# Attention with 30 sum steps on VectorE, the query eviction on ScalarE, a full-size mean matmul, and context three steps behind

## The diff under test

Six things change. VectorE sums 30 steps instead of 28; the first two steps' tiles are added together into ACC, where the first was copied before, and the exponential that reuses either slot waits for this one add. ScalarE evicts the query instead of VectorE, one step after its last matmul. The query matmuls are spread over 24 steps of a window of 32 instead of 20. Rope is one multiply over both halves and one add, at a point eight steps after the last query matmul, instead of two multiplies and an add spread over steps. Context (and the sum matmuls with it) runs in front of scores and three steps behind, with logarithm, inverse and normalisation one step later. The matmul of the mean in the first mixture has 128 equal output rows instead of one.

```diff
 NKEY = 8192
 NST = 32
 NU = 2 * NH
-NDVE = 28
+NDVE = 30
 SLABT = 8
 NSLAB = 64 // SLABT
 ISQ = 1.0 / math.sqrt(128.0)
...
 
 ADDS = []
 for _s, (_, _, _, _n) in enumerate(STEPS):
-    ADDS.append((ADDS[-1] if ADDS else 0) + (1 if _n < NDVE else 0))
-
-Q0, Q1 = 3, 22
+    ADDS.append((ADDS[-1] if ADDS else 0) + (1 if 0 < _n < NDVE else 0))
+
+Q0, Q1 = 4, 27
 QMM = {}
+QEND = {}
 for _w in range(NU - 2):
     _l = [s for s, st in enumerate(STEPS) if st[0] // 32 == _w and Q0 <= st[0] % 32 <= Q1]
     for _k, _s in enumerate(_l):
         QMM[_s] = (_w, DT * _k // len(_l), DT * (_k + 1) // len(_l))
+    QEND[_l[-1]] = _w + 2
 
 
 def build_program():
...
         def pe_second_pass(t):
             t.wait_ge(vLP, 1)
             for k in range(2):
-                t.matmul(half(PA, k)[0:1, :], BSN[:, :], half(LP, k), start=True, stop=False)
-                mm = t.matmul(half(PA, k)[0:1, :], CST[0:1, 2:3], LGS[0:1, k * CH:(k + 1) * CH],
+                t.matmul(half(PA, k), BSN[:, :], half(LP, k), start=True, stop=False)
+                mm = t.matmul(half(PA, k), NROW[:, :], LGS[0:1, k * CH:(k + 1) * CH],
                               start=False, stop=True)
             mm.then_inc(tM2, 1)
             t.wait_ge(aNM, 1)
...
                         t.wait_ge(vXB, i - 2)
                     for k in range(2):
                         t.matmul(half(OB[i % 3], k), bt(i), half(LP, k), start=True, stop=False)
-                        mm = t.matmul(half(OB[i % 3], k), ONES[0:1, :], half(NM, k),
+                        mm = t.matmul(half(OB[i % 3], k), ONES[:, :], half(NM, k),
                                       start=False, stop=True)
                     mm.then_inc(tO, 1)
                 if i >= 2:
...
                 t.wait_ge(dV[2 * n // SLABT], 16 * (h // 4 + 1))
             if n == 0:
                 if U < 2:
-                    t.wait_ge(vQe, U + 1)
+                    t.wait_ge(aQe, U + 1)
                 elif U == 2:
                     t.wait_ge(aLv, 1)
                 else:
...
                               start=(n == 0 and k == 0), stop=(n == NST - 1 and k == 1))
             mm.then_inc(tC, 1)
             if n == NDVE:
-                t.wait_ge(vQe, min(U + 4, NU))
+                t.wait_ge(aQe, min(U + 4, NU))
                 if U > 0:
                     t.wait_ge(aLn, U)
             if n == NST - 1:
...
 
         def pe_attention(t):
             for s in range(NS):
-                pe_scores(t, s)
-                if s >= 2:
-                    pe_ctx(t, s - 2)
+                if s >= 3:
+                    pe_ctx(t, s - 3)
                 if s in QMM:
                     pe_q(t, *QMM[s])
-            for s in (NS - 2, NS - 1):
+                pe_scores(t, s)
+            for s in (NS - 3, NS - 2, NS - 1):
                 t.wait_ge(aP, s + 1)
                 pe_ctx(t, s)
 
...
 
         def ac_second_pass(sc):
             sc.wait_ge(tM2, 1)
-            sc.activation(NM, PA[0:1, :], AF.Copy).then_inc(aNM, 1)
+            sc.activation(NM, PA[:, :], AF.Copy).then_inc(aNM, 1)
             for i in range(DT):
                 sc.wait_ge(vXB, i + 1)
                 if i >= 2:
...
             sc.wait_ge(aLn, U + 1)
             sc.activation(RL[:, :], RL[:, :], AF.Exp, scale=-1.0).then_inc(aRL, 1)
 
+        def ac_q_evict(sc, q):
+            sc.wait_ge(tQ, 2 * q + 2)
+            if q == 0:
+                sc.wait_ge(dLP, 16)
+            else:
+                sc.wait_ge(vRope, q)
+            sc.activation(QRAW, half(PC, q) if q < 2 else PQ, AF.Copy).then_inc(aQe, 1)
+
         def ac_attention(sc):
+            for q in range(2):
+                ac_q_evict(sc, q)
             for s in range(NS):
 
                 sc.wait_ge(tS, s + 1)
-                if s >= 4 and STEPS[s - 4][3] < NDVE:
-                    sc.wait_ge(vAcc, ADDS[s - 4])
+                if s >= 4:
+                    _, h, tt, n = STEPS[s - 4]
+                    if n == 0:
+                        sc.wait_ge(vAcc, ADDS[IDX[2 * h + tt, 1]])
+                    elif n < NDVE:
+                        sc.wait_ge(vAcc, ADDS[s - 4])
                 sc.activation(pslot(s), SC[s % 2][:, :], AF.Exp,
-                              bias=CST[:, 0:1], scale=ISQ).then_inc(aP, 1)
-                if unit_end(s - 2) is not None:
-                    ac_ln_sum(sc, unit_end(s - 2))
+                              bias=-SHIFT, scale=ISQ).then_inc(aP, 1)
+                if s - 1 in QEND:
+                    ac_q_evict(sc, QEND[s - 1])
                 if unit_end(s - 3) is not None:
-                    ac_inv_sum(sc, unit_end(s - 3))
+                    ac_ln_sum(sc, unit_end(s - 3))
+                if unit_end(s - 4) is not None:
+                    ac_inv_sum(sc, unit_end(s - 4))
             ac_ln_sum(sc, NU - 1)
             ac_inv_sum(sc, NU - 1)
 
...
             v.wait_ge(dBT, 16)
             v.tensor_reduce(BSUM[:, :], BT[:, :], AX.X, ALU.add).then_inc(vWS, 1)
             v.wait_ge(vWS, 2)
-            v.tensor_scalar(BSN[:, :], BSUM[:, :], -1.0 / D, None, ALU.mult).then_inc(vWS, 1)
+            v.tensor_scalar(BSN[:, :], BSUM[:, :].broadcast_to([128, 128]), -1.0 / (128 * D), None,
+                            ALU.mult).then_inc(vWS, 1)
 
         def dv_route(v, F):
             v.wait_ge(tSq, (F + 1) * DT)
...
             v.tensor_tensor(RCS[:, 1024:2048], RCS[:, 1024:2048], TMP[:, :],
                             ALU.mult).then_inc(vRCS, 1)
 
-        def dv_q_evict(v, q):
-            if q == 0:
-                v.wait_ge(dLP, 16)
-            v.wait_ge(tQ, 2 * q + 2)
-            v.tensor_copy(QRAW, half(PC, q) if q < 2 else PQ).then_inc(vQe, 1)
-
-        def dv_rope_cos(v, q):
+        def dv_rope(v, q):
             if q == 0:
                 v.wait_ge(vRCS, 1)
-            v.wait_ge(vQe, q + 1)
-            v.tensor_tensor(T1, QRAW, RCS[:, (q % 2) * CH:(q % 2 + 1) * CH],
-                            ALU.mult).then_inc(vT, 1)
-
-        def dv_rope_sin(v, q):
+            v.wait_ge(aQe, q + 1)
             v.wait_ge(dRot, 32 * (q + 1))
-            v.tensor_tensor(T2, QSW, RCS[:, TOK + (q % 2) * CH:TOK + (q % 2 + 1) * CH],
-                            ALU.mult).then_inc(vT, 1)
-
-        def dv_rope_add(v, q):
-            v.wait_ge(vT, 2 * q + 2)
+            v.tensor_tensor(T12, Q12, RC4[:, :, q % 2, :], ALU.mult).then_inc(vT, 1)
+            v.wait_ge(vT, q + 1)
             v.tensor_tensor(qc(q // 2, q % 2), T1, T2, ALU.add).then_inc(vRope, 1)
 
         def dv_ctx(v, U):
...
 
         def dv_attention(v):
             for q in range(2):
-                dv_q_evict(v, q)
-                dv_rope_cos(v, q)
-                dv_rope_sin(v, q)
-                dv_rope_add(v, q)
+                dv_rope(v, q)
             for s in range(NS):
                 G, h, tt, n = STEPS[s]
                 U = 2 * h + tt
-                if n < NDVE:
+                if 0 < n < NDVE:
                     v.wait_ge(aP, s + 1)
-                    if n == 0:
-                        v.tensor_copy(acc(tt), pslot(s)).then_inc(vAcc, 1)
+                    if n == 1:
+                        v.tensor_tensor(acc(tt), pslot(IDX[U, 0]), pslot(s),
+                                        ALU.add).then_inc(vAcc, 1)
                     else:
                         v.wait_ge(vAcc, ADDS[IDX[U, n - 1]])
                         v.tensor_tensor(acc(tt), acc(tt), pslot(s), ALU.add).then_inc(vAcc, 1)
...
                     v.wait_ge(vAcc, ADDS[s])
                     v.tensor_tensor(RL[:, :], half(acc(tt), 0), half(acc(tt), 1),
                                     ALU.add).then_inc(vFold, 1)
-                if G // 32 < NU - 2:
-                    q = G // 32 + 2
-                    if G % 32 == 22:
-                        dv_q_evict(v, q)
-                    if G % 32 == 24:
-                        dv_rope_cos(v, q)
-                    if G % 32 == 26:
-                        dv_rope_sin(v, q)
-                    if G % 32 == 28:
-                        dv_rope_add(v, q)
-                if unit_end(s - 4) is not None:
-                    dv_ctx(v, unit_end(s - 4))
+                if s - 8 in QEND:
+                    dv_rope(v, QEND[s - 8])
+                if unit_end(s - 5) is not None:
+                    dv_ctx(v, unit_end(s - 5))
             dv_ctx(v, NU - 1)
 
         def dv_out(v):
...
             v.memset(SQW[:, 9:10], 1.0)
             v.memset(CST[:, 0:1], -SHIFT)
             v.memset(CST[:, 1:2], EPS)
-            v.memset(CST[:, 2:3], -1.0 / D).then_inc(vConst, 1)
+            v.memset(NROW[:, :], -1.0 / (128 * D)).then_inc(vConst, 1)
             dv_first_pass(v)
             dv_bsum(v)
             dv_route(v, 0)
...
                 s.dma_start(xslot1(i), x_t[i]).then_inc(dX[i], 16)
             for q in range(NU):
 
-                s.wait_ge(vQe, q + 1)
+                s.wait_ge(aQe, q + 1)
                 if q > 0:
                     s.wait_ge(vRope, q)
```

(16 more changed lines are left out.)

## The computation

```python
# x: (2, 4096, 4096); 32 query heads, 8 key/value heads, head dimension 128, 8192 keys
def _L0_attn_ref(hidden_states, Wq, Wo, kv_cache, block_table):
    q = (hidden_states @ Wq).reshape(B, S, 32, 128).transpose(0, 2, 1, 3)
    q = _rope(q)                       # q * cos + rotate_half(q) * sin
    K, V = ...                         # kv_cache[block_table], each head used by 4 query heads
    scores = jnp.einsum('bhsd,bhtd->bhst', q, K) / jnp.sqrt(128.)
    attn = jax.nn.softmax(scores, axis=-1)
    ctx = jnp.einsum('bhst,bhtd->bhsd', attn, V)
    return ctx.transpose(0, 2, 1, 3).reshape(B, S, H) @ Wo

def _L0_ffn_ref(x, A, B, Wr, br):
    scores = 8 * softmax(einsum('bsd,hd->bsh', x, Wr) + br)
    low = jnp.einsum('bsd,hrd->bshr', x, A)
    return 2 * jnp.einsum('bshr,hor,bsh->bso', low, B, scores)

x = x + 0.5 * _L0_ffn_ref(_layernorm(x), A, B, Wr, br)
x = x + _L0_attn_ref(_layernorm(x), Wq, Wo, kv_cache, block_table)
x = x + 0.5 * _L0_ffn_ref(_layernorm(x), A, B, Wr, br)
```

## The kernel as it stood

| | us |
|---|---|
| time, median of 3 runs (3257.21 to 3403.75) | 3259.42 |
| the profiled execution | 3261.62 |
| span of its slowest core (cores 3245.2 to 3260.0) | 3260.0 |
| PE busy in the span | 3136.3 (96%) |
| DVE busy | 2435.7 (75%) |
| ACT busy | 2404.6 (74%) |
| from 600 to 1000 us: PE, DVE, ACT busy of 400 | 394.18, 371.03, 367.48 |

### One profiled run, no edit

How to read it: one execution, slowest core, us unless ns; L and a number is a source line. 1 busy time by engine, 2 the same in 40 slices (tenths; PEclk the granted TensorE clock), 3 DMA queues, 4 the chain that set the end, 5 groups by cost and what they waited for, 6 DMA issues and landing times.

```text
span 3260.0 us, 44495 instructions; the slowest of 8 cores (3245.2 to 3260.0 us)
## 1 busy us (share of the span) xinstructions
PE 3136.3 (96%) x13758; PEld 1313.9 (40%) x13758; DVE 2435.7 (75%) x2351; ACT 2404.6 (74%) x2318; POOL 123.9 (4%) x234
## 2 busy tenths in 40 slices
PE   7999999999999999999999999999999899999995
PEld 2124444444444444444444444444444334444441
DVE  3359998998999999999999999899899880000005
ACT  4349998999899899989998999899999891111110
POOL 0100001000000000010001000000000000000000
PEclk9579999999999999999999999999999999999998
DMA  8510014012300320031004111310220327533327
GB/s 234 107 18 17 17 29 63 17 24 36 51 17 17 47 39 17 17 57 31 17 17 68 18 23 30 56 25 17 40 45 11 63 81 183 138 67 65 65 52 264
DMA packets 61177, 179.16 MB, mean 55 GB/s; under 512 B 7956, under 2 KB 16276, under 8 KB 56340
## 3 DMA queue, kind: packets, MB, share of 16 engines
q0 software_dynamic: 33120, 104.99, 20.2%
q1 hardware_dynamic: 27828, 71.32, 6.5%
HBM read 251.11 MB, written 21.76 MB: 84 GB/s over the span
## 4 chain that ended last, share of the span: by engine, by line
PE 82%; DVE 7%; issue 4%; ACT 4%; DMA 3%; DVEq 0%; SPq 0%; ACTq 0%; POOL 0%; POOLq 0%
PE PC L391 14%; PE PA L374 12%; PE PB L374 12%; PE PX L361 11%; PE PX L391 7%; PE PA L430 7%; PE PB L430 7%; DVE ACC L672 5%; ACT PT L527 3%; PE PX L403 3%; DMA QQ<-QQ 2%; PE PX L400 1%; PE PX L263 1%; PE PC L261 1%; PE PX L335 1%
## 5 line engine op out<-in xcount | busy, mean ns | idle before, releaser
L672 DVE TENSOR_TENSOR ACC<-ACC,PT 128x1024 f32<-128x1024 f32 x1728 | 2029.9, 1221 | 131.9 <-ACT PT L527 121.9
L527 ACT ACTIVATE PT<-PB,CST 128x1024 bf16<-128x1024 f32 x1024 | 1142.6, 1116 | 110.1 <-DVE ACC L672 55.2
L527 ACT ACTIVATE PT<-PA,CST 128x1024 bf16<-128x1024 f32 x1024 | 1142.1, 1115 | 98.3 <-PE PA L374 81.8
L391 PE MATMUL PC<-PT,VT 128*128 128x512 bf16 x2752 | 820.8, 380 | 0.3 <-ACT PT L527 0.3
L374 PE MATMUL PB<-QC,KT 128*128 128x512 bf16 x2048 | 610.8, 380 | 43.2 <-ACT PT L527 30.2
L361 PE MATMUL PX<-XB,WQ 128*128 128x512 bf16 x1984 | 629.8, 380 | 0.0
L374 PE MATMUL PA<-QC,KT 128*128 128x512 bf16 x2048 | 610.0, 379 | 15.7 <-ACT PT L527 14.3
L391 PEld LDWEIGHTS PC<-PT,VT 128*128 128x128 bf16 x2752 | 268.8, 98 | 327.9 <-issue 4.4
L391 PE MATMUL PX<-PT,VT 128*128 128x512 bf16 x1344 | 400.4, 380 | 0.0
L374 PEld LDWEIGHTS PB<-QC,KT 128*128 128x128 bf16 x2048 | 183.9, 97 | 333.1 <-issue 164.0
L374 PEld LDWEIGHTS PA<-QC,KT 128*128 128x128 bf16 x2048 | 185.4, 97 | 295.6 <-issue 136.1
(11 more groups left out here) (180 smaller groups left out, 1271.1 us busy)
## 6 DMA issues: line engine op xcount, KB each, us to landing
WQ<-wq POOLq DMA_DIRECT2D x64, 512.0 KB, 5.2
XB<-wo POOLq DMA_DIRECT2D x32, 1024.0 KB, 7.8
KT<-kt POOLq DMA_DIRECT2D x64, 256.0 KB, 4.0
VT<-vt POOLq DMA_DIRECT2D x64, 256.0 KB, 4.1
QC<-x SPq DMA_DIRECT2D x20, 512.0 KB, 19.9
XB<-x SPq DMA_DIRECT2D x19, 512.0 KB, 13.4
QQ<-QQ SPq DMA_DIRECT2D x128, 64.0 KB, 2.4
y<-XB SPq DMA_DIRECT2D x10, 512.0 KB, 10.0
```

Source lines behind the costliest of these rows:

```text
L391: mm = t.matmul(CB[U % 3], vtile(2 * n + k), half(pslot(s), k), start=(n == 0 and k == 0), stop=(n == NST - 1 and k == 1))
L527: sc.activation(pslot(s), SC[s % 2][:, :], AF.Exp, bias=CST[:, 0:1], scale=ISQ).then_inc(aP, 1)
L672: v.tensor_tensor(acc(tt), acc(tt), pslot(s), ALU.add).then_inc(vAcc, 1)
```

## Forecast, written ahead of the run

Attention was taken as the bound, with TensorE, VectorE and ScalarE close together. A unit falling from 38.1 to 37.7 us plus 0.6 us of vanished wait summed to -1.0 us x 62 = -62 us: 3198 us, range 3160 to 3245.

## Measured

The kernel now needs 2.5% less time.

The kernel after took 3180.22 us (median of five runs; lowest 3178.41) against 3259.42 us before: 79 us less, ratio 0.9754, 95% interval 0.974 to 0.9768.

A forecast was written before the change was run, and what follows sets the result against it.

The forecast's parts named there:

- The mean matmul and the constants weigh nothing.: First mixture's mean matmul and the constants: both were put at no gain in the forecast time.
- The exponential at 1.00 us in the steps without query matmuls.: Attention, ScalarE: its pitch of 1.00 us governs the eight steps of a unit after the change without query matmuls.
- The order of context and scores changes nothing on TensorE.: Attention: context three behind and in front of scores is the same cycle as two behind and after them.
- The typical unit from 38.1 to 37.7 us.: Attention, 32-step window: 38.1 us before; after, 27.6 with query matmuls, 9.7 without, about 0.4 latency, 37.7 us.
- TensorE lost matmuls, as forecast: Attention: a unit loses four of its eight sum matmuls, 0.86 us; TensorE's work falls from about 37.1 to 36.2 us.
- the forecast 35.8 to 36.7: VectorE's work in us per attention unit: gains two adds (2.3), loses the eviction (0.68), copy and one rope start (0.1).
- The way to the other side: exponentials held up by the one add that frees the first two tiles of a unit, 1.7 us a unit.: Attention: with VectorE backlogged, scores stall 1.7 us, giving 39.5 us a unit, about 3305 us; slower by over 2%: 0.04.
- The wait for the rotation vanishes, worth 0.6 us a unit.: Attention: rope seven steps after the eviction ends the wait, 32.6 us over 49 units; perhaps 0.6 us a unit.
- the forecast of -61 us: Whole kernel: the predicted gain, summed there as -1.0 us x 62 = -62 us, to about 3198 us.

## Review

### Why the prediction held in its total and not in its terms

The main cause of the 79 us is the mean matmul of the first mixture. Put alone into the kernel before, it took the time from 3258.9 to 3208.4 us, 50.5 us less. The second cause is the exponential's bias as a constant, in place of a column of a tile in SBUF: with both edits and nothing else the time was 3184.7 us, another 23.7 us, and with the bias alone taken back from the full change the time rose from 3178-3180 to 3209-3210 us. All that the change does to the order and balance of attention brings another 5 to 8 us, which the intervals do not tell from nothing.

- **"The mean matmul and the constants weigh nothing."** This is the step that failed, twice. The first time it was the mean matmul. It stands in the second pass of the first mixture, ahead of attention, in each of 32 tiles: two of a tile's six matmuls had one row of input, which became 128 equal rows. In the kernel before, a tile took 3.00 us, with TensorE busy for 90.00 of 90 us and its clock granted at 0.50, while in full size the stage ran at 0.94 and took 49.3 us in place of 97.4. That TensorE was busy for the whole stretch looked like a stage bound by its amount of work; the granted clock in the same row said that it ran at half speed. With the one-row matmuls left out it also ran at 0.94 (stage 44.1 us), though TensorE then sat idle for nearly 5 of 30 us, so a lack of work was not the reason. All these kernels entered the stage at 0.50, and only the one with one-row matmuls stayed there. The Trainium skill, TensorE: Matmul & The Clock Gate, section "What's actually happening", says of the clock that "the default state is throttled, and activity releases the throttle". By that rule alone a TensorE that is busy without a gap would have had the high clock; the trace shows 0.50 there, so one-row matmuls among the full ones kept the clock low though the engine was never idle. Why they do is not shown.
- **The exponential at 1.00 us in the steps without query matmuls.** This is the second failure of that step. The pitch was taken from the kernel before, though the change took a column of constants out of this instruction. It went from 1115 to 1026 ns, and from 1.00 to 0.91 us between the starts of two in direct succession. The Trainium skill, ScalarE: Activation LUTs, section "What ACT_TABLE_LOAD costs", says that each per-partition pointer operand adds about 93 ns to an ACTIVATE; the trace agrees, 1115 - 1026 = 89 ns.
- **The order of context and scores changes nothing on TensorE.** No run took this order alone. The runs bear it only as part of the rest of the change, which together is worth 5 to 8 us.
- **The typical unit from 38.1 to 37.7 us.** It came to 38.0, and only with the shorter exponential; with the bias back in its column it was 38.4 to 38.5, longer than before. TensorE lost matmuls, as forecast, and VectorE's work came to 36.5 us a unit (1822.99 of 1900 us), within the forecast 35.8 to 36.7. What the sum left out are waits of the exponentials for VectorE: 64.3 us from 600 to 2500 us, an estimated 1.3 us a unit. With rope four steps behind the query eviction in place of seven, the typical unit was 37.6 us and these waits were gone.
- **The way to the other side: exponentials held up by the one add that frees the first two tiles of a unit, 1.7 us a unit.** In the kernel after, from 600 to 2500 us, no exponential waited for that add. They waited for later ones, such as the first behind rope and normalisation, and it cost 0.4 us a unit. So the engine was rightly named, and the place was another.
- **The wait for the rotation vanishes, worth 0.6 us a unit.** It vanished between 600 and 2500 us. Every fourth pair of units lost its extra 2.3 to 4.1 us and the last one 5.6 us: by those pairs, an estimated 7 x 3.3 + 5.6 = 29 us in 64 units, 0.45 us a unit. It was paid for at 0.4 us a unit by the late rope, so that it shows little in the total.

That the forecast of -61 us came near the measured -79 was luck: attention gave 33 us of the 62 forecast, 24 to 30 of which the bias brings by itself, and a stage that had not been looked at gave 50.

### What to carry to other kernels

Read the granted clock beside the busy share in each stage: where TensorE is busy throughout and the clock is 0.50, look at the shape of the matmuls before their number. Look at every operand that an edit drops from an instruction that runs thousands of times; 2048 exponentials at 89 ns less gave 24 to 30 us, for the edit of one argument. When a consumer of a DMA is moved later, ask what the new place collides with: here rope three steps later took 17 us of waits away and made each of 64 units 0.4 us longer, as its burst of work held up the adds behind it.

### What the runs showed of the hardware that was not expected

- Two matmuls in six with one row of input between full ones: granted clock 0.50 over 90 us of unbroken work, from a start at 0.50; with them in full size or left out, from the same start, 0.94 to 0.99 from 100 to 130 us.
- At the low clock a one-row matmul began 0.54 us after the one before it, a full-size one 0.43 us: the smaller matmul was the slower one to pass. Its weight load is recorded as beginning only with it (104.98 us for both), where the full-size kernel loads ahead (98.78 us for a matmul at 99.21).
- In the kernel before, a stall of TensorE of 2.68 us in attention, waiting for an exponential, was followed by matmuls of 1.01 us a pair where 0.59 is usual, and a granted clock of 0.88 from 816 to 830 us. The pair of units around it took 80.2 us in place of 76.2, so the stall cost more than its own 2.68 us.
